# Written-out head steps, spread residual and norm work, and no matmuls with zeros in a gated cross-attention kernel

## What was changed

The head loops are written out. The residual, the statistics, the normalisation and the transposes of the other half, which lay in steps 12 to 14 of each half, lie in steps 7 to 14: residual pieces in 7 and 9, statistics in 8 and 10 (and the rstd of GpSimd with them), normalisation in 11 and 12, transposes in 13 and 14, one of the two 128-column pieces in each. The sums in PSUM are opened by the first real matmul's `start` flag and no longer by matmuls with zeros (four in the experts' part, four in the head part). The first pass of the experts' loop is written out on TensorE.

```diff
-        def all_heads(engine, step):
-            for h in range(2):
-                for N in ((0, 1), (HEADS, HEADS + 1))[h]:
-                    step(N % HEADS, h, N % 2, N)
-                with engine.Fori(1, HEADS // 2 - 2) as pair:
-                    for par in range(2):
-                        step(2 * pair + par, h, par, None)
-                for N in range(h * HEADS + HEADS - 4, (h + 1) * HEADS):
-                    step(N % HEADS, h, N % 2, N)
+        def all_heads(step):
+            for N in range(LAST + 1):
+                step(N % HEADS, N // HEADS, N % 2, N)
-        BACK = {HEADS - 4: (1, 0), HEADS - 3: (1, 1), 2 * HEADS - 4: (2, 0), 2 * HEADS - 3: (2, 1)}
-        TURN = {HEADS - 2: 3, 2 * HEADS - 2: 4}
+        BACK = {7: 0, 9: 1}
+        STATS = {8: 0, 10: 1}
+        APPLY = {11: 0, 12: 1}
+        TURN = {13: 0, 14: 1}
...
# GpSimd, head_pool
-                if at in BACK:
-                    k, piece = BACK[at]
+                if n in STATS:
+                    k, piece = h + 1, STATS[n]
                     rstd_of((8 + 2 * k + piece, (k % 2) * HTILES + 2 * piece))
...
# ScalarE, head_act
-                if at in TURN:
-                    xt_high(TURN[at], (3, 7), TURN[at] % 2)
+                if n in TURN:
+                    xt_high(h + 3, (3, 3), 1 - h, (TURN[n],))
...
# VectorE, residual and head_vec
-                if k < 4:
-                    v.wait_ge(x_new, 4 + 2 * k + i + 1)
-                    ln_stats(tt)
+            def new_stats(k, i):
+                v.wait_ge(x_new, 4 + 2 * k + i + 1)
+                ln_stats((k % 2) * HTILES + 2 * i)
...
-                if at in TURN:
-                    k = TURN[at] - 2
-                    ln_apply(9 + 2 * k, (k % 2) * HTILES + 2)
...
-                if at in BACK:
-                    k, piece = BACK[at]
-                    residual(k, piece, 3)
-                    if piece:
-                        ln_apply(8 + 2 * k, (k % 2) * HTILES)
-                if at in TURN:
-                    xt_low(TURN[at], (3, 7), TURN[at] % 2)
+                k = h + 1
+                if n in BACK:
+                    residual(k, BACK[n], 3)
+                if n in STATS:
+                    new_stats(k, STATS[n])
+                if n in APPLY:
+                    ln_apply(8 + 2 * k + APPLY[n], (k % 2) * HTILES + 2 * APPLY[n])
+                if n in TURN:
+                    xt_low(k + 2, (3, 3), k % 2, (TURN[n],))
...
# TensorE
-            for j in range(4):
-                mm(bank[j][:], zeros[:, 0:P], zeros[:], start=True, stop=False, skip_group_check=True)
-            with pe.Fori(0, GROUPS - 1) as m:
+            moe_pe(0, first=True)
+            with pe.Fori(1, GROUPS - 1) as m:
                 moe_pe(m)
...
-            def open_output():
-                for o in range(OT_):
-                    mm(bank[o][:], zeros[:, 0:P], zeros[:], start=True, stop=False, skip_group_check=True)
...
-                    head_output(N - 2, at == HEADS + 1)
+                    head_output(N - 2, at in (2, HEADS + 2), at == HEADS + 1)
...
-                if at in BACK:
+                if n in BACK:
                     pe.wait_ge(k_lo, N + 2)
-                    block_back(*BACK[at], 3)
-                if at in TURN:
+                    block_back(k, BACK[n], 3)
+                if n in TURN:
                     pe.wait_ge(k_lo, N + 2)
-                    xt_transpose(TURN[at], (3, 7), TURN[at] % 2)
+                    xt_transpose(k + 2, (3, 3), k % 2, (TURN[n],))
```

More of the change, by code:

```diff
@@ L116, in flamingo @@
         gwlo = place("gwlo", [P, KT, EXPERTS], F32R)
-        zeros = place("zeros", [P, 512], BF16)
         R = top[0]
@@ L401, in head_loads @@
                     sp.wait_ge(prod_lo, 8)
-                if h == 0 and at is None:
+                if h == 0 and 2 <= n <= HEADS - 5:
                     c = bass.ts(n - 2, PIECE)
@@ L411, in _ @@
             load_wq(1, 1)
-            all_heads(sp, head_loads)
+            all_heads(head_loads)
             load_ph(HEADS - 1, LAST)
@@ L426, in _ @@
             nc.gpsimd.memset(ones[:], 1.0).then_inc(const, 1)
-            nc.gpsimd.memset(zeros[:].bitcast(F32), 0.0).then_inc(const, 1)
             pool.wait_ge(pool_own, 1)
@@ L542, in head_pool @@
                 softmax_norm(N, par, 0)
-                if at is None or at + 2 <= LAST:
+                if at + 2 <= LAST:
                     pool.wait_ge(k_turned, N + 2)
                     norm_keys(*ahead(n, h, 2))
-                if at is None or at + 2 <= LAST:
+                if at + 2 <= LAST:
                     query_weights_low(N + 2)
@@ L550, in head_pool @@
                 softmax_norm(N, par, 1)
-                if h == 1 and at is None:
+                if h == 1 and 2 <= n <= HEADS - 5:
                     pool.wait_ge(ff_hi, n - 1)
@@ L574, in _ @@
             norm_keys(1, 0, 1)
-            all_heads(pool, head_pool)
+            all_heads(head_pool)
             for i in range(2):
@@ L755, in _ @@
             head_product_high(6)
-            all_heads(s, head_act)
+            all_heads(head_act)
             out_high(LAST - 1)
@@ L1098, in head_vec @@
                     V.tensor_copy(wfhi[FFR:2 * FFR, WFT, :], wff[FFR:2 * FFR, WFT, :]).then_inc(ff_hi, 1)
-                if at in BACK:
-                    k, piece = BACK[at]
-                    residual(k, piece, 3)
-                    if piece:
-                        ln_apply(8 + 2 * k, (k % 2) * HTILES)
-                if at in TURN:
-                    xt_low(TURN[at], (3, 7), TURN[at] % 2)
+                k = h + 1
[7 more added lines that the diff above has]
+                    xt_low(k + 2, (3, 3), k % 2, (TURN[n],))
             query_weights_high(0, 16)
-            residual(0, 0, 0)
-            residual(0, 1, 2)
+            for i in range(2):
+                residual(0, i, 2 * i)
+                new_stats(0, i)
             head_product_low(0)
@@ L1122, in _ @@
             head_product_low(6)
-            all_heads(v, head_vec)
+            all_heads(head_vec)
             out_low(LAST - 1)
@@ L1154, in _ @@
                     residual(3, 0, 2)
+                    new_stats(3, 0)
                 if k == 1:
                     residual(3, 1, 3)
+                    new_stats(3, 1)
                 if k == 2:
@@ L1199, in _ @@
             key_tiles(0, range(TILES), 0)
-            pe.wait_ge(const, 4)
+            pe.wait_ge(const, 3)
             def mix_in(b):
@@ L1266, in gate_up, with down_half @@
                     ins.then_inc(up_mm if j else gate_mm, 1)
-            def down_half(it, t, h, last):
+            def down_half(it, t, h, first, last):
                 n2 = it * 2 + h
@@ L1272, in down_half @@
                     w = slice(2 * DIM + o * P, 2 * DIM + (o + 1) * P)
-                    ins = three(mm, bank[2 * o + h][:], whi[t][:, w], wlo[t][:, w], hidhi[h][:], hidlo[h][:], False, last)
+                    ins = three(mm, bank[2 * o + h][:], whi[t][:, w], wlo[t][:, w], hidhi[h][:], hidlo[h][:], first, last)
                 ins.then_inc(down, 1)
@@ L1290, in _, with moe_pe @@
             pe.wait_ge(ce0_out, 2)
-            for j in range(4):
-                mm(bank[j][:], zeros[:, 0:P], zeros[:], start=True, stop=False, skip_group_check=True)
-            def moe_pe(m, last=False):
+            def moe_pe(m, first=False, last=False):
                 for t in range(PARTS):
@@ L1300, in moe_pe @@
                             gate_up(it + 1, (t + 1) % PARTS, h, False)
-                        down_half(it, t, h, end)
-            with pe.Fori(0, GROUPS - 1) as m:
+                        down_half(it, t, h, first and t == 0, end)
+            moe_pe(0, first=True)
+            with pe.Fori(1, GROUPS - 1) as m:
                 moe_pe(m)
@@ L1394, in weighted_context, with head_output @@
                 ins.then_inc(context_mm, 1)
-            def head_output(N, last):
+            def head_output(N, first, last):
                 pe.wait_ge(ctxo_lo, N + 1)
@@ L1399, in head_output @@
                 for o in range(OT_):
-                    ins = three(mm, bank[o][:], phhi[:, tile_cols(o)], phlo[:, tile_cols(o)], ohi[:], olo[:], False, last)
+                    ins = three(mm, bank[o][:], phhi[:, tile_cols(o)], phlo[:, tile_cols(o)], ohi[:], olo[:], first, last)
                 ins.then_inc(head_out, 1)
-            def open_output():
-                for o in range(OT_):
-                    mm(bank[o][:], zeros[:, 0:P], zeros[:], start=True, stop=False, skip_group_check=True)
             def head_pe(n, h, par, at):
@@ L1412, in head_pe @@
                 scores(N)
-                if at is not None and at - 1 in TURN:
-                    pe.wait_ge(xt_lo, 2 * TURN[at - 1] + 2)
+                if n == HEADS - 1 and h == 0:
+                    pe.wait_ge(xt_lo, 8)
                 if at != LAST:
@@ L1421, in head_pe @@
                     probs_T(N - 1, 1 - par)
```

(20 more changed lines are left out.)

## The program it belongs to

```python
x = x + tanh(g_xattn[0]) * L0_xattn(layernorm(x), ctx)
x = x + tanh(g_ffn[0]) * L0_ffn(layernorm(x))          # 32 experts, all computed, weighted
x = x + tanh(g_xattn[1]) * L1_xattn(layernorm(x), ctx)
x = x + tanh(g_ffn[1]) * L1_ffn(layernorm(x))

def L1_xattn(x, c):                                    # per head
    q = rmsnorm(x @ Wq, gq); k = rmsnorm(c @ Wk, gk); v = c @ Wv
    return softmax(q @ k.T / sqrt(128)) @ v @ Wo       # summed over heads
```

## Baseline

| what | us |
|---|---|
| time, median of 3 | 588.6 |
| the profiled execution's own time | 590.03 |
| its span | 588.2 |
| TensorE busy | 561.5 |
| VectorE / ScalarE / GpSimd busy | 445.2 / 317.5 / 312.6 |
| TensorE in the chain that ended last | 88% of the span |
| from `block_back`'s four transposes (382.84) to the matmul behind them (383.20) | 0.36 |
| from both pieces of `xt_transpose` (392.81) to the matmul behind them (393.60) | 0.79 |
| from the experts' four matmuls with zeros (69.31) to the matmul behind them (70.00) | 0.69 |
| idle of TensorE behind the first two matmuls with zeros of the head part, before 276.12 (waits for `qlo`) | 0.45 |

### Profiler output for the unedited kernel

One profiled execution on the slowest core, in us unless ns is written; L12 is line 12 of the kernel. 1 busy time (PEld: TensorE's weight loads), 2 busy tenths in 40 slices (PEclk: granted clock), 3 DMA queues, 4 the chain that ended last, 5 costly groups with the idle time before them and its releaser, 6 DMA issues.

```text
span 588.2 us, 10219 instructions
## 1 busy us (share of the span) xinstructions
PE 561.5 (95%) x3116; PEld 477.4 (81%) x3116; DVE 445.2 (76%) x897; ACT 317.5 (54%) x694; POOL 312.6 (53%) x307
## 2 busy tenths in 40 slices
PE   6999999999999999997799999989999999888996
PEld 3788788888888888875699999879899999777885
DVE  3876488878887788658688888888899999956544
ACT  3855533434334343335677777757777777653432
POOL 4444375756657566304566666656677777630000
PEclk9997999999999999999899999999999999999998
DMA  7700231211222210000112222111111111010002
GB/s 225 297 1 1 77 112 62 79 69 49 89 65 78 66 50 27 0 11 18 37 60 82 79 80 80 62 55 55 54 55 54 54 54 50 23 37 19 0 1 71
DMA packets 24853, 35.82 MB, mean 61 GB/s; under 512 B 3100, under 2 KB 20060, under 8 KB 24572
## 3 DMA queue, kind: packets, MB, share of 16 engines
q1 hardware_dynamic: 24828, 35.51, 18.3%
HBM read 25.93 MB, written 1.18 MB: 46 GB/s over the span
## 4 chain that ended last, share of the span: by engine, by line
PE 88%; DVE 5%; ACT 3%; issue 1%; POOL 1%; DMA 1%; SPq 0%; DVEq 0%; POOLq 0%; ACTq 0%
PE bank L276 25%; PE bank L277 25%; PE bank L278 25%; PE bank L1383 5%; PE bank L1357 2%; PE bank L1340 2%; PE bank L1207 1%; PE bank L1319 1%; PE bank L1313 1%; ACT kraw L602 1%; DMA gates<-in_gates 1%; ACT A L610 1%; PE bank L1233 1%; PE bank L1185 0%; DVE qlo L1031 0%
## 5 line engine op out<-in xcount | busy, mean ns | idle before, releaser
L719 ACT ACTIVATE Pm<-bank,nbias,qsc 128x256 f32<-128x256 f32 x128 | 72.3, 582 | 46.0 <-DVE nbias L1045 46.0
L531 POOL TENSOR_TENSOR Pm<-Pm,prec 128x512 f32<-128x512 f32 x64 | 66.7, 1042 | 53.0 <-DVE nbias L1045 30.6
L657 ACT ACTIVATE hidhi<-hid 128x512 fp32r<-128x512 f32 x48 | 30.3, 632 | 117.4 <-DVE hid L961 98.1
L464 POOL TENSOR_TENSOR wlo<-wraw,whi 128x768 fp32r<-128x768 f32 x24 | 44.1, 1840 | 72.7 <-ACT whi L663 72.7
L957 DVE TENSOR_TENSOR act<-act,CE 128x512 f32<-128x512 f32 x48 | 65.2, 1358 | 19.0 <-ACT act L651 19.0
L276 PE MATMUL bank<-XThi,wlo 128*128 128x512 f32 x192 | 75.0, 390 | 0.0
L278 PE MATMUL bank<-XTlo,whi 128*128 128x512 f32 x192 | 74.7, 389 | 0.0
L277 PE MATMUL bank<-XThi,whi 128*128 128x512 f32 x192 | 74.7, 389 | 0.0
L1041 DVE TENSOR_REDUCE smax<-bank 128x2 f32<-128x512 f32 x64 | 43.8, 684 | 13.3 <-PE bank L278 13.3
L476 POOL TENSOR_TENSOR ksq<-kraw 128x512 f32 (+1 forms) x32 | 44.2, 1381 | 15.0 <-DVE kss L841 9.4
L523 POOL TENSOR_TENSOR qsc<-qss,mhalf 128x4 f32<-128x4 f32 x32 | 32.3, 1010 | 29.0 <-DVE qss L1037 29.0
(11 more groups left out here) (192 smaller groups left out, 1662.1 us busy)
## 6 DMA issues: line engine op xcount, KB each, us to landing
wraw<-in_moe SPq DMA_DIRECT2D x24, 384.0 KB, 3.0
wqraw<-in_wq SPq DMA_DIRECT2D x32, 128.0 KB, 2.1
phhi<-PHhi SPq DMA_DIRECT2D x32, 128.0 KB, 2.0
phlo<-PHlo SPq DMA_DIRECT2D x32, 128.0 KB, 2.1
CE<-combine SPq DMA_DIRECT2D x7, 512.0 KB
wo<-in_wo SPq DMA_DIRECT2D x1, 2048.0 KB, 13.7
wff<-in_wff SPq DMA_DIRECT2D x10, 192.0 KB, 2.6
x<-in_x SPq DMA_DIRECT2D x2, 512.0 KB, 5.9
```

The costliest lines, as they stand in the source:

```text
L464: nc.gpsimd.tensor_tensor(wlo[t][:], wraw[t][:], f32(whi[t][:]), ALU.subtract).then_inc(w_lo, 1)
L531: nc.gpsimd.tensor_tensor(pm, pm, prec[par][:, b, :].unsqueeze(2).broadcast_to([P, 2, SEQ]), ALU.mult).then_inc(s_norm, 1)
L719: act_(Pm[par][:, b, i, :], bank[4 + b][:, tile_cols(i, SEQ)], ACT.Exp, bias=nbias[:, b, i:i + 1], scale=qsc[par][:, 2 * b + i:2 * b + i + ...
```

## Forecast, written ahead of the run

The prediction took TensorE to bound the head part. Gains of 4.1 us from spreading the work (2.8 + 1.3) and 1.5 us from the zeros summed to 5.6 us, so 583.0 us, range 580.5 to 585.4 us.

## On the chip

The edit saved 1.1% of the run time.

The kernel after takes 581.98 us (median of 4, 581.39 to 583.10) against 588.43 us for the kernel before beside it (median of 4): ratio 0.9891, 95% interval 0.9872 to 0.9910, so 5.3 to 7.5 us faster. The profiled execution of the kernel after took 583.1 us with a span of 581.3 us.

What follows compares the result with a forecast made beforehand.

Steps and rivals of the forecast that it cites:

- TensorE bounds the head part, 7.40 us a plain step: Head part: 7.40 us from one transposed probability to the next, with no TensorE idle time in a plain step.
- Writing the loops out brings nothing: Head loops: looped steps are as long as written-out ones, so writing them out should bring nothing by itself.
- The way to slower: 20 looped steps become code fetched once; 0.42 us lost each, 8.4 us, gives 591.4 us; chance of slower 0.05.
- The ends of the halves hold 3.7 and 5.0 us of stalls: Half 0's four end steps hold 3.7 us of stalls, half 1's three 5.0; the scores' maximum starts late.
- A piece of 0.7 us fits VectorE's idle time before the maximum: Spread-out steps: a residual piece or normalisation, about 0.7 us, fits VectorE's idle 0.73 us before the first reduction.
- the statistics overrun by 0.3: Steps with statistics: 0.75 us and the aggregation, some 1.05 us, overrun VectorE's idle time by 0.3 us.
- 0.9 us of stalls left in half 0, 3.7 in half 1: Stalls left after spreading: 0.9 us in half 0, about 3.7 in half 1 from weight copies and the last step.
- 2.8 + 1.3 us from the halves: Gain from spreading the work: 2.8 us in half 0 plus 1.3 in half 1, 4.1 us together.
- The zeros cost 0.6 us in the head part, 0.7 to 0.9 in the experts', nothing before the first head: Matmuls with zeros: 0.6 us in a step of 8.02, 0.7 to 0.9 in the experts' part; removal gains 1.5 us.
- the range: Whole kernel's time: 580.5 to 585.4 us around the predicted 583.0 us.

## Review

### Why the prediction was right, step by step

The main cause: the kernel is faster because VectorE's work for the other half of the tokens no longer piles up between two heads. In the head part, from head 0's to head 31's transposed probabilities, the trace went from 240.55 us to 235.62 us. With the loops written out alone it was 240.32 us (587.96 us in all, no difference that can be measured), with the zeros gone too 239.93, and the new placement alone took off 4.31 us, whether the zeros were there or not.

- *TensorE bounds the head part, 7.40 us a plain step.* Held: the steps without extra work took 7.39 to 7.41 us after, but for the last step of half 0 (7.49), the second of half 1 (7.55), and the first and the last of all (7.03 and 7.95), whose work differs.
- *Writing the loops out brings nothing.* Nearly: 0.23 us over 31 steps in the trace, nothing in the times. The way to slower, code fetched once at 0.42 us a step, did not happen: 39 packets of instructions against 25, and steps of 7.40 us. The Trainium skill, "Runtime: NRT & Kernel Launch", Instruction fetch mechanics, says that straight code is fetched ahead and its cost mostly hidden; this trace agrees, with the same 7.40 us looped and written out.
- *The ends of the halves hold 3.7 and 5.0 us of stalls, because VectorE's residual and statistics make the maximum late.* Held. With each piece's statistics put back beside its residual, and no work added, the four steps that then held both took 8.51 to 8.53 us instead of 7.82 to 7.99, and the head part grew by 2.77 us. At the end of that chain TensorE waits for two things that both start behind the first maximum: the first four of its eight transposes for `olo`, the split of an earlier head's context, made by VectorE, and the last four for GpSimd's product of the probabilities. At the first stall before the change they started 0.11 us behind the end of `olo` and 0.05 us behind the end of the product. The prediction named `olo`, for the last step alone, and not the product. It also named only the residual and the statistics; the normalisation and the split stood in the same place, and no run tells their shares apart.
- *A piece of 0.7 us fits VectorE's idle time before the maximum, the statistics overrun by 0.3; 0.9 us of stalls left in half 0, 3.7 in half 1.* Measured 0.9 and 3.4. In half 0 the number was luck: the only overrun that the prediction gave there was the statistics', and it cost TensorE nothing (7.40 us), as `olo` still ended 0.28 us early. The stalls left are mostly at the two turned pieces (8.02 and 8.24 us a step), where VectorE waits 1.10 and 1.05 us for ScalarE's half of the split; the prediction had no term for them in half 0. In half 1 it named both causes: 1.8 of the 3.4 us are in the last step, and most of the rest in steps in which weight copies meet the moved work (7.71 and 7.83 us with a normalisation, where half 0 has 7.40).
- *2.8 + 1.3 us from the halves.* Measured 2.8 and 1.6.
- *The zeros cost 0.6 us in the head part, 0.7 to 0.9 in the experts', nothing before the first head.* Measured 0.39, 0.92 and nothing. The prediction's 0.6 was the whole excess of the second half's second step, 8.02 us. With the loops written out that step takes 7.93 us with the zeros and 7.55 without in the new placement, and 7.91 and 7.54 in the old one: 0.1 us of the 8.02 went with the loop, and 0.15 stay without zeros, so the term was half as large again as what it measured. Before the first head, from `block_back` to head 0's transposed probabilities, it is 25.87 us with the zeros and without, in two profiles of the same clock. The experts' part, from its first transposes to `block_back`, took 199.05 us before and 198.13 after, 199.05 again with the zeros put back. Its first pass was written out or looped together with this, and no run has one without the other; the four zeros' own place in the trace is 0.69 us.

The terms as measured, in the traces, are 4.31 for the placement, 0.39 and 0.92 for the zeros and 0.23 for writing out: 5.85 us where 5.6 was forecast. The timed difference is 6.45 us with an interval of 5.3 to 7.5. The profiles differ by 6.9: the other 1.05 is 1.65 us before the experts' part less 0.6 at the end. The 1.65 us go with the granted clock and not with the change: the experts' first transposes began at 62.0 us in the two of six profiles where the clock from 40 to 60 us was 0.74 (before, and the old placement without zeros), and at 60.4 in the four where it was 0.83. The 0.6 at the end is clock as well: the last eight transposes took 1.94 us in the profile of after, where the clock had fallen to the 1.2 GHz level (0.74 from 574.4 to 577.6 us), and 1.06 us before, at 1.00. The time of 581.98 us lies in the range. Without the zeros, with the old placement, the timed gain was 2.0 to 4.3 us where the trace shows 1.5; those executions had a mean clock of 0.993 against 0.989, for which I estimate 1.2 to 1.6 us.

### What to carry to other kernels

When one engine is full, give side work on the others the size of their idle time in one step, and look at which chain that work stands in front of (here the maximum and its bias, and behind them a split on VectorE and a product on GpSimd); 0.7 us at a time was all but free where 1.7 us at once cost 0.7 us on the full engine. Price a step by the distance between the same instruction's starts in two steps: it found 0.1 us where whole executions spread by 2 to 4. A run of several like instructions can hide a second wait in its middle: here eight transposes took 1.19 us instead of 1.03, and the last four had waited for another engine. Beside a timed difference of a few us look at the mean granted clock of both sets of executions. A matmul that only opens a sum can be the first real one's start flag.

### What the runs showed of the hardware

**A stretched instruction.** In ten steps of half 1, each behind a copied piece of weights, VectorE's second bias, of two values, took 0.92 to 0.94 us where it takes 0.16 in half 0 (0.82 to 0.87 before the change). After, VectorE and GpSimd in step 23:

```profile
458.94 0.93 DVE L1040 SCALAR_TENSOR_TENSOR nbias<-smax,qsc 128x2 f32<-128x2 f32 x1
```

```profile
458.84 1.01 POOL L549 TENSOR_TENSOR wflo<-wff,wfhi 128x384 fp32r<-128x384 f32 x1
```

GpSimd's subtraction, which reads two tiles, began 0.10 us earlier and ended at 459.85; the bias, which also reads two, ended at 459.87. So the small instruction lasted as long as its neighbour. The Trainium skill, "SBUF — State Buffer", "SBUF: two separate sides", says that a VectorE instruction with two SBUF inputs and a GpSimd instruction that reads SBUF exclude each other, the later one waiting in full. This trace agrees, with 0.93 us. The stretch uses up 0.77 us of VectorE's idle time in each of these steps. This was not priced in the prediction. The steps that held nothing else stayed at 7.40 us; those that also held moved work took up to 0.43 us more than their likes in half 0 (the second normalisation, 7.83 against 7.40), and no run shows how much of that is the bias and how much the copies.

**The granted clock moves between executions.** The windows' rows give TensorE's busy time, the granted clock, and the DMA. Before:

```profile
40.00:60.00 20.00, 20.00 (x90) 0.74 0.01 1
283.00:292.00 9.00, 7.78 (x45) 0.81 0.14 46
```

With the loops written out alone:

```profile
40.00:60.00 20.00, 19.74 (x95) 0.83 0.00 1
283.00:292.00 9.00, 8.25 (x60) 1.00 0.20 61
```

Between `block_back` before the heads and head 0's transposed probabilities, three profiles (before, after, and after with the zeros) have 27.42 us, the other three 25.87 to 25.89. The 1.55 us go with the granted clock from 283 to 292 us: 0.81 to 0.84 in the first group, where it fell to the 1.2 GHz level for a while behind TensorE's 2.01 us wait for `qlo` and 0.53 us wait for `klo`, and 1.00, all at 2.4 GHz, in the second, behind waits of the same lengths. Which group a kernel falls into does not follow the change. The same shows from 40 to 60 us: 0.74 in two profiles and 0.83 in four, and the experts' part begins 1.6 us later in the two. The repeated times jump by about as much (583.6 to 583.9 and 585.2 to 585.6 us for one kernel). The Trainium skill, "TensorE: Matmul & The Clock Gate", Part 1: The HAM clock gate, tells of a clock that varies from run to run at a kernel's start; these traces show it in the middle of a kernel as well, with the 1.55 us. Two such stretches (1.65 and 1.55 us) make some 3 us by which the spans of two single profiles can differ for no reason in the kernel.
